# GpSimd makes the product with B of scan unit 5 of each half-layer, in the slot of H that its scan fills

### What is the reference?

```python
def selective_scan(u, dt, A, Bm, Cm, Dp):        # B, L = 4, 256; 384 channels; 16 states
    def step(h, inp):
        u_t, dt_t, B_t, C_t = inp
        dA = jnp.exp(dt_t[:, :, None] * A)
        h = dA * h + (dt_t * u_t)[:, :, None] * B_t[:, None, :]
        y = jnp.einsum('bin,bn->bi', h, C_t)
        return (h, y)
    ...
    return jnp.moveaxis(ys, 0, 1) + u * Dp

def mamba_layer(x, p):
    h = rmsnorm(x, nw)
    u, z = jnp.split(jnp.einsum('blh,ch->blc', h, in_w), 2, axis=-1)
    u = jax.nn.silu(causal_conv(u, cw, cb))
    proj = jnp.einsum('bli,ci->blc', u, xp_w)
    dt_r, Bm, Cm = (proj[..., :R], proj[..., R:R + N], proj[..., R + N:])
    dt = jax.nn.softplus(jnp.einsum('blr,ir->bli', dt_r, dtw) + dtb)
    y = selective_scan(u, dt, -jnp.exp(a_log), Bm, Cm, dp) * jax.nn.silu(z)
    return x + jnp.einsum('bli,hi->blh', y, ow)
```

### What does the change do?

For unit 5 of every half-layer (tile m = 1, state group q = 1) VectorE leaves out its product. GpSimd makes it from DTU and BR in SBUF, between its C products of units 2 and 3, and writes it into slot v % 3 of H; it waits there for the sum of unit v - 3 to be done. The scan of unit 5 reads it from H and overwrites it in place. The waits that count VectorE's products are renumbered to eleven a half-layer.

```diff
--- before.py
+++ after.py
@@ -232,6 +232,12 @@
 RING = 3
 LAYERS_PER_TURN = 16
 BC_ROW = 96
+POOL_UNIT = 5
+
+
+def products_of_dve(j, u):
+
+    return (UNITS - 1) * j + u + (u < POOL_UNIT)


 def mamba(nc, c, XT, FO, d):
@@ -581,7 +587,7 @@
                  "rstd_squared rstd_scaled newton_half rstd_exact h_ready proj_in xi_ready conv_in u_sum u_ready "
                  "g_ready xp_in dtr_ready bc_copied bc_stored b_in0 b_in1 b_in2 b_in3 c_in0 c_in1 c_in2 c_in3 dt_in "
                  "dt_abs dt_relu dt_exp one_plus dt_log kept_ready log_ready lost_done log1p_done dt_parts dtu_ready "
-                 "dt_marked dtup_ready da_ready dbu_done scan_done hc_first hc_done y_in out_next in_next early_next dt_next "
+                 "dt_marked dtup_ready da_ready dbu_done pool_dbu scan_done hc_first hc_done y_in out_next in_next early_next dt_next "
                  "diag_next d_in")

         with stage_semaphores(nc, names) as s, nc.Block() as block:
@@ -658,7 +664,7 @@
                 g = 1 - i
                 for q in range(QUADS // 2, QUADS):
                     if j > 0:
-                        sp.wait_ge(s["dbu_done"], UNITS * (j - 1) + 2 * QUADS + q + 1)
+                        sp.wait_ge(s["dbu_done"], products_of_dve(j - 1, 2 * QUADS + q))
                     sp_load_rows(sp, s, i, "b", q)
                     if j > 0:
                         sp.wait_ge(s["hc_done"], UNITS * (j - 1) + 2 * QUADS + q + 1)
@@ -685,7 +691,7 @@
                     sp.dma_start(WDT[:, :], layer_of("m_dt", turn, t)).then_inc(s["dt_next"], 16)
                 sp.wait_ge(s["bc_stored"], 16 * (j + 1))
                 for q in range(QUADS // 2):
-                    sp.wait_ge(s["dbu_done"], UNITS * j + 2 * QUADS + q + 1)
+                    sp.wait_ge(s["dbu_done"], products_of_dve(j, 2 * QUADS + q))
                     sp_load_rows(sp, s, g, "b", q)
                     if q == 0 and i == 0:
                         sp.wait_ge(s["h_ready"], KC * (j + 1))
@@ -771,7 +777,7 @@
                 if j > 0:
                     act.wait_ge(s["dtu_ready"], IT * (j - 1) + m + 1)
                 if j > 0 or m > 0:
-                    act.wait_ge(s["dbu_done"], UNITS * j + QUADS * m)
+                    act.wait_ge(s["dbu_done"], products_of_dve(j, QUADS * m - 1) if m else (UNITS - 1) * j)
                 nc.scalar.copy(DTUP[:, :], DTU[:, m, half[j % 2]]).then_inc(s["dtup_ready"], 1)

             nc.scalar.preload_act_table_set(EXP_LN_SET)
@@ -838,6 +844,17 @@
                 nc.gpsimd.tensor_tensor(H[:, v % RING, rest, :], H[:, v % RING, rest, :], CR[:, q, rest, :],
                                         ALU.mult).then_inc(s["hc_done"], 1)

+            def dbu(j, u):
+                v, (m, q) = UNITS * j + u, divmod(u, QUADS)
+                loads = j if q < QUADS // 2 else j + 1
+                if loads > 0:
+                    pool.wait_ge(s[f"b_in{q}"], 16 * loads)
+                if v >= RING:
+                    pool.wait_ge(s["y_in"], v - RING + 1)
+                dtu = DTU[:, m:m + 1, half[j % 2]]
+                nc.gpsimd.tensor_tensor(H[:, v % RING, :, :], dtu.to_broadcast([P, QROWS, HALF]), BR[:, q, :, :],
+                                        ALU.mult).then_inc(s["pool_dbu"], 1)
+
             for j in range(steps):
                 i, g = j % 2, 1 - j % 2
                 pool_gate(pool, s, g, IT - 1, IT * j + 1)
@@ -846,6 +863,7 @@
                 if j > 0:
                     pool_dt(pool, s, i, j - 1, IT - 1)
                 times_c(j, 2)
+                dbu(j, POOL_UNIT)
                 times_c(j, 3)
                 if i == 0:
                     pool_a(pool, s, (j // 2 + 1) % 2, j // 2 + 1)
@@ -876,23 +894,28 @@
                             dve.wait_ge(s[f"b_in{q}"], 16 * loads)
                     if v > 0:
                         dve.wait_ge(s["scan_done"], v)
-                    nc.vector.tensor_tensor(
-                        DB[:, :, :], DTUP[:, :].rearrange("p (a t) -> p a t", a=1).to_broadcast([P, QROWS, HALF]),
-                        BR[:, q, :, :], ALU.mult).then_inc(s["dbu_done"], 1)
+                    dbu = H[:, v % RING, :, :] if u == POOL_UNIT else DB[:, :, :]
+                    if u != POOL_UNIT:
+                        nc.vector.tensor_tensor(
+                            dbu, DTUP[:, :].rearrange("p (a t) -> p a t", a=1).to_broadcast([P, QROWS, HALF]),
+                            BR[:, q, :, :], ALU.mult).then_inc(s["dbu_done"], 1)
                     if u == 1:
                         dve_skip_last(dve, s, g, j)
                     elif u == QUADS + 2:
                         dve_skip(dve, s, i, j, 0)
                     elif u == 2 * QUADS + 1:
                         dve_skip(dve, s, i, j, 1)
-                    dve.wait_ge(s["dbu_done"], v + 1)
+                    if u == POOL_UNIT:
+                        dve.wait_ge(s["pool_dbu"], j + 1)
+                    else:
+                        dve.wait_ge(s["dbu_done"], products_of_dve(j, u))
                     dve.wait_ge(s["da_ready"], QROWS * (v + 1))
                     if v >= RING:
                         dve.wait_ge(s["y_in"], v - RING + 1)
                     nc.vector.tensor_tensor_scan(
                         H[:, v % RING, :, :].rearrange("p r t -> p (r t)"),
                         DA[:, v % RING, :, :].rearrange("p r t -> p (r t)"),
-                        DB[:, :, :].rearrange("p r t -> p (r t)"), 0.0, ALU.mult, ALU.add
+                        dbu.rearrange("p r t -> p (r t)"), 0.0, ALU.mult, ALU.add
                         ).then_inc(s["scan_done"], 1)
                     if u == 1:
                         dve_residual(dve, s, g, j, X)
```

### What did one profiled run look like?

One profiled execution on the slowest core, in us unless ns is written; L12 is line 12 of the kernel. 1 busy time (PEld: TensorE's weight loads), 2 busy tenths in 40 slices (PEclk: granted clock), 3 DMA queues, 4 the chain that ended last, 5 costly groups with the idle time before them and its releaser, 6 DMA issues. The chain is left out here.

```text
span 5734.3 us, 40533 instructions
## 1 busy us (share of the span) xinstructions
PE 4559.1 (80%) x12405; PEld 2175.8 (38%) x12405; DVE 3820.4 (67%) x2943; ACT 2589.5 (45%) x4337; POOL 2598.4 (45%) x1158
## 2 busy tenths in 40 slices
PE   2598898988988989889887889979831118999995
PEld 1233333333333333333333446635520004556452
DVE  0399999999999999999997440033169982111263
ACT  0476676766767666676675332220212221111142
POOL 4288888888888888888886000000003320000000
PEclk9899999999999999999998889975755558999996
DMA  0232322323223232232321001000100001101100
GB/s 8 81 127 76 132 85 108 124 79 132 93 100 130 81 124 95 98 130 81 124 97 71 9 9 33 29 11 0 50 9 0 0 0 30 32 25 33 29 1 8
DMA packets 67155, 356.53 MB, mean 62 GB/s; under 512 B 15932, under 2 KB 19718, under 8 KB 32062
## 3 DMA queue, kind: packets, MB, share of 16 engines
q1 hardware_dynamic: 62230, 347.17, 17.1%
q10 hardware_dynamic: 2696, 6.63, 0.4%
q0 software_dynamic: 2048, 0.59, 0.1%
HBM read 350.63 MB, written 3.74 MB: 62 GB/s over the span
## 5 line engine op out<-in xcount | busy, mean ns | idle before, releaser
L832 POOL TENSOR_TENSOR H<-H,CR 128x2048 f32<-128x2048 f32 x352 | 1591.9, 4530 | 352.1 <-DVE H L892 352.1
L892 DVE TENSOR_TENSOR_SCAN H<-DA,DB 128x2048 f32<-128x2048 f32 x384 | 1696.7, 4418 | 77.8 <-PE Y L715 69.6
L715 PE MATMUL Y<-H,ident 128*128 128x512 f32 x3072 | 1448.1, 622 | 103.0 <-POOL H L832 103.0
L767 ACT ACTIVATE DA<-DT,A 128x512 f32<-128x512 f32 x1536 | 974.7, 710 | 142.9 <-DVE H L892 141.6
L715 PEld LDWEIGHTS Y<-H,ident 128*128 128x128 f32 x3072 | 605.2, 201 | 944.1 <-issue 776.4
L879 DVE TENSOR_TENSOR DB<-DTUP,BR 128x2048 f32<-128x2048 f32 x384 | 882.2, 2298 | 82.2 <-ACT DTUP L775 61.6
L1353 PE MATMUL R<-XT,WU 96*128 96x512 f32 x960 | 424.3, 604 | 26.5 <-PEq L52 26.5
L419 PE MATMUL R<-FO,WIN 96*128 96x512 f32 x792 | 370.5, 604 | 37.9 <-ACT G L467 32.9
L436 PE MATMUL R<-U,DG 128*128 128x508 f32 (+3 forms) x792 | 356.7, 593 | 6.8 <-ACT U L427 6.8
L1389 DVE SCALAR_TENSOR_TENSOR ACC<-D,G,ACC 128x192 f32<-128x192 f32 x144 | 60.1, 418 | 407.1 <-PE D L1363 407.1
L1664 POOL MEMSET MASK<- 128x384 f32 x1 | 0.4, 418 | 718.7 <-POOLq L52 718.7
(11 more groups left out here) (442 smaller groups left out, 6211.6 us busy)
## 6 DMA issues: line engine op xcount, KB each, us to landing
BR<-bc_rows SPq DMA_DIRECT2D x130, 1024.0 KB, 6.9
CR<-bc_rows SPq DMA_DIRECT2D x130, 1024.0 KB, 6.4
DG<-m_diag SPq DMA_DIRECT2D x17, 768.0 KB, 4.3
WU<-s_up SPq DMA_DIRECT2D x11, 1152.0 KB, 7.1
WIN<-m_in SPq DMA_DIRECT2D x17, 576.8 KB, 4.9
WD<-s_down SPq DMA_DIRECT2D x10, 576.0 KB, 3.6
WU<-a_w SPq DMA_DIRECT2D x9, 576.0 KB, 4.3
WL<-m_out SPq DMA_DIRECT2D x17, 288.0 KB, 2.8
```

The costliest lines, as they stand in the source:

```text
L715: ins = nc.tensor.matmul(Y[:, :], c["ident"][:, :], H[:, v % RING, r, :], start=(n == 0), stop=(n == STATE - 1))
L767: nc.scalar.activation(DA[:, v % RING, r, :], DT[:, m, half[j % 2]], ACT.Exp, scale=A[:, t % 2, at:at + 1]).then_inc(s["da_ready"], 1)
L832: nc.gpsimd.tensor_tensor(H[:, v % RING, :, :], H[:, v % RING, :, :], CR[:, q, :, :], ALU.mult).then_inc(s["hc_done"], 1)
L892: nc.vector.tensor_tensor_scan(H[:, v % RING, :, :].rearrange("p r t -> p (r t)"), DA[:, v % RING, :, :].rearrange("p r t -> p (r t)"), DB ...
```

### What were the times without the change?

| | |
|---|---|
| median of 3 runs | 5731.35 us (5716.01 to 5743.47) |
| the profiled execution | 5736.04 us, span 5734.3 us |
| busy in the span | PE 4559.1 us (80%), DVE 3820.4 (67%), POOL 2598.4 (45%), ACT 2589.5 (45%) |
| busy from 300 to 3100 us (Mamba stack) | DVE 2697.23 us, PE 2496.09, POOL 2305.55, ACT 1919.31 of 2800.00 |
| granted TensorE clock, 300 to 3100 us | 0.96 of full |
| scans' wait for TensorE's sums (y_in) | 69.6 us in 56 waits |

### What was expected?

VectorE was taken as nearly full (81 of about 89 us a half-layer), but TensorE's late sums as setting the delay: 3.6 us a half-layer, times 32, so 115 us more, giving 5846 us, between 5775 and 5895.

### Faster or slower?

Run time went up by 3.5%.

| | before | after |
|---|---|---|
| median | 5731.94 us | 5932.94 us |
| range of 4 runs | 5716.01 to 5743.47 us | 5931.1 to 5936.69 us |
| the profiled execution | 5736.04 us, span 5734.3 us | 5931.1 us, span 5929.4 us |
| PE, DVE, ACT, POOL busy in the span | 4559.1, 3820.4, 2589.5, 2598.4 us | 4620.7, 3881.2, 2589.4, 2866.4 us |

The ratio is 1.0353, with a 95% interval of 1.0328 to 1.0379: 201 us slower, 6.3 us in each of the 32 half-layers. In the changed kernel TensorE's sums are L721, the C products L838, VectorE's B products L899, GpSimd's L855, the scans L915 and the small operation on A (128x48, every other half-layer) L583.

What follows compares the result with a forecast made beforehand.

Steps and rivals of the forecast that it cites:

- The direction and the path: Mamba half-layer: slower (0.85), GpSimd's wait delaying C product and TensorE's sum of unit 3, then sum of unit 4, scan 7.
- VectorE's saved 2.30 us: One product fewer on VectorE per half-layer; yet scan 5 would start 1.7 us later instead of 2.3 us earlier.
- the late start: TensorE's sum of unit 3, behind GpSimd's C product ending at 2075.43: 4.1 us late, moving scan 7 by about 4 us.
- the duration of the sum of unit 3: TensorE's sum of unit 3 after the late C product: taken as 3.60 us, ending at 2079.0 instead of 2074.93.
- The discount: Where scan 0 of the next half-layer does not wait for TensorE, a little is absorbed: 3.6 us a half-layer taken.
- The rival: GpSimd's 352 us idle before C products absorbs wait and product; VectorE's 2.30 us times 32 gives 5658 us; faster: 0.08.

### Why the change made it slower than predicted

**The main cause.** GpSimd's product for unit 5 needs the slot of H that unit 2 used, so it waits for TensorE's sum of unit 2, and GpSimd, which works in order, holds the C product of unit 3 back behind it. TensorE's sum of unit 3, its last convolution, its x projection and its sum of unit 4 all follow in that order, and the scan of unit 7 waits for the last. In the changed kernel the sum of unit 3 started 4.0 us late and ran 2.2 us longer on the mean of the half-layers, and scan 7 started 6.25 us late, which over 32 half-layers is the measured 201 us (6.3 each). With this order kept and the scan of unit 5 reading a product of VectorE's from PSUM again, the kernel still took 5932.4 us (the changed one 5932.9); with GpSimd's product also moved one place, behind the C product of unit 3, it took 5744.9 us, against 5729.2 for the kernel before on the same chip.

**The direction and the path were right.** The prediction said that VectorE's saved 2.30 us would not count, that the product would start only at the end of the sum of unit 2, and that the sum of unit 3 would start some 4 us late and pass this on to scan 7. All of this is in the trace; the late start, computed as 4.1 us, was 4.0 on the mean. Read on the clock of the kernel before, GpSimd's C product of unit 3 ended at 2075.49 where 2075.43 was predicted. A run with GpSimd's wait at that place but without its product took 5734.1 us (ratio 1.0006, 0.9988 to 1.0023): the wait used up all but 0.3 us of the slack, and the 4.5 us product behind it had none left.

**The size was wrong, and the step that failed is the duration of the sum of unit 3.** It was taken as 3.60 us, as in the kernel before. But the late C product left TensorE idle for 4.05 us, the granted clock fell to 0.50 (1.2 GHz), and the sum took 5.88 us in the half-layer read, 5.81 on the mean. The Trainium skill, page "TensorE: Matmul & The Clock Gate", section "What's actually happening", says that a gate sets the array's clock by how busy it has been recently; this trace agrees, with 0.50 right behind the idle time and 1.00 six microseconds later. In the kernel whose scan reads PSUM, four unused matmuls in that gap brought the sum to 3.70 us at a granted clock of 1.00 and the time from 5932.4 to 5871.9 us. So of the 201 us the clock at this sum is worth 60 by that run, or 71 by the mean duration (2.2 x 32); the rest comes with the late start.

**The discount was wrong too.** The prediction computed 4.1 us a half-layer and took 3.6, for half-layers that might absorb a part. In the changed kernel nothing was absorbed: scan 7 was 6.25 us late and the half-layer 6.23 us longer. With 4.0 for the late start and 2.2 for the duration the sum is 6.2 x 32 = 198 us, near the measured 201; with 3.6 alone it was 115, a forecast of 5846 us whose range ended at 5895. With the filler matmuls 141 us were left, 4.4 a half-layer and not 4.0 to 4.1: in every second half-layer the sum of unit 2 already ended 0.9 to 1.6 us later than before, behind a stretch at a granted clock of 0.53, and some 0.4 us was made good at the half-layer's end.

**A cost was missed that did not count here.** The prediction let the scan of unit 5 take 4.42 us from H as from PSUM. It took 8.64 us: both of its inputs now came from SBUF, and it was held until GpSimd's running product had ended. When VectorE wrote the product into H itself, with no product on GpSimd, the same scan took 6.10 to 6.56 us, the rest of a C product that had started 2.3 us earlier plus its own 4.3; where the scan came first it took 4.42 us, and an operation of 0.37 us on GpSimd took 4.60. The Trainium skill, page "SBUF — State Buffer", section "Who interferes with whom", says that a VectorE instruction with two SBUF inputs contends with a GpSimd instruction that reads SBUF, that the shared pair of ports is an exclusive lock, and that the order of issue decides who is held. The traces agree: a C product issued 0.12 to 0.14 us ahead held the scan to its end, and where scan and small operation started within 0.01 us, the scan mostly took its usual 4.42 us and the small operation waited. With the scan reading PSUM the small operation took 0.37 us beside it. In the changed kernel this was hidden, as VectorE would have waited for TensorE's late sum anyway: without the new form it waited 3.16 us before the skip term of unit 6 and 2.10 us before scan 7. It came to light once TensorE was on time. With GpSimd's product one place later the kernel took 5823.7 us, 92.7 over the kernel before on its chip, and with the scan reading PSUM besides 5744.9, 15.7 over, so 77 us. The two costs do not add: removing the exclusion alone gave nothing, moving the product alone gave 108 us, both together 185.

**The rival.** That GpSimd's idle time would absorb wait and product and VectorE's 2.30 us come through whole, for 5658 us, was false at the chosen place. Behind the C product of unit 3 the idle time did absorb the product, but the second half stayed false: the product could not start before the sum of unit 2 there either. The scan of unit 5 waited 4.25 us for it where VectorE left its product out and 1.89 us where VectorE made all twelve, and in both kernels it started 40.8 us after scan 0, where the kernel before has 38.5. A product that GpSimd can start earlier, or put where the scan needs no second SBUF input, was not tried.

### What carries over to other kernels?

Before giving an engine that works in order one more instruction, look at what stands behind it in its queue, and measure the slack of that instruction's consumer, not the idle time of the engine: here GpSimd's idle time was enough, yet with the scan reading PSUM the same product cost some 185 us more at one place than at the next. If the added work makes TensorE wait for some microseconds, here 4, price the matmuls behind the gap at half clock too; filler matmuls may pay, here 60 us. And when an operand moves from PSUM to SBUF, check whether VectorE's instruction then has two SBUF inputs while GpSimd is busy.

### What did the runs show of the hardware?

- A scan of 128x2048 from SBUF and PSUM ran beside GpSimd's products at 4.42 us; from two SBUF operands it and GpSimd's instruction ran one after the other: 8.65 us when issued 0.14 us after a C product, 6.5 us when issued 2.3 us after one, 4.42 us when it was let through first.
- A small operation is held as well: GpSimd's on 128x48 took 4.36 and 4.60 us instead of 0.37, and 0.37 beside a scan that reads PSUM. And a waiting scan came ahead of GpSimd's next instruction when the running one ended, though that instruction was ready at once.
- One idle stretch of 4.05 us on TensorE brought its granted clock from 1.00 to 0.50 and made the four fp32 matmuls of a sum take 5.4 to 6.6 us, 5.8 on the mean, instead of 3.6.
